# Attention heads with two sets of buffers, another order of issue, and the output transposes of a head moved into the next head

**Profiler page.** One profiled execution on the slowest core, in us unless ns is written; L12 is line 12 of the kernel. 1 busy time (PEld: TensorE's weight loads), 2 busy tenths in 40 slices (PEclk: granted clock), 3 DMA queues, 4 the chain that ended last, 5 costly groups with the idle time before them and its releaser, 6 DMA issues.

```text
span 3085.6 us, 34321 instructions; the slowest of 8 cores (3069.0 to 3085.6 us)
## 1 busy us (share of the span) xinstructions
PE 2410.5 (78%) x12560; PEld 1103.9 (36%) x12560; DVE 839.9 (27%) x2611; ACT 682.2 (22%) x1178; POOL 20.3 (1%) x27
## 2 busy tenths in 40 slices
PE   0646583374356337999999999999999999999995
PEld 0313231132123113443444444444444444444442
DVE  2402414424442441221222222222221222222223
ACT  2223332222222222211211211211212212212210
POOL 0000000000000000000000000000000000000000
PEclk9866585585567558999999999999999999999996
DMA  6040000000004003014015015014024024023014
GB/s 172 0 68 1 1 14 1 1 14 1 1 1 69 1 1 57 1 28 82 1 20 90 1 25 85 1 31 80 1 36 74 1 42 68 1 50 61 1 55 164
DMA packets 33508, 107.81 MB, mean 35 GB/s; under 512 B 1200, under 2 KB 1456, under 8 KB 32320
## 3 DMA queue, kind: packets, MB, share of 16 engines
q0 software_dynamic: 25616, 75.56, 15.1%
q1 hardware_dynamic: 7728, 30.05, 3.0%
HBM read 168.59 MB, written 8.39 MB: 57 GB/s over the span
## 4 chain that ended last, share of the span: by engine, by line
PE 75%; DVE 10%; ACT 6%; issue 5%; DMA 2%; another core or an unknown queue 1%; DVEq 0%; ACTq 0%; SPq 0%; POOL 0%; POOLq 0%
PE ps_y L779 29%; PE ps_m1a L748 15%; PE ps_m1b L748 15%; PE ps_s L389 5%; ACT ethead L471 2%; PE ps_s L670 2%; PE ps_a L568 2%; DVE attpre L609 1%; DVE attpre L619 1%; DVE tmpsb L615 1%; PE ps_s L464 1%; DMA y<-ybuf 1%; PE ps_lg L231 1%; PE ps_s L468 1%
## 5 line engine op out<-in xcount | busy, mean ns | idle before, releaser
L779 PE MATMUL ps_y<-h1g,w2sb 128*128 128x512 bf16 x4096 | 893.0, 379 | 0.0
L779 PEld LDWEIGHTS ps_y<-h1g,w2sb 128*128 128x128 bf16 x4096 | 398.1, 98 | 483.0 <-issue 7.3
L748 PE MATMUL ps_m1a<-xn_bf,w1sb 128*128 128x512 bf16 x2048 | 497.4, 387 | 2.4
L748 PE MATMUL ps_m1b<-xn_bf,w1sb 128*128 128x512 bf16 x2048 | 493.4, 385 | 0.0
L758 DVE TENSOR_TENSOR h1g<-h1t,gbc 128x512 bf16<-128x512 bf16 x512 | 217.8, 425 | 764.1 <-ACT h1t L755 764.1
L785 DVE TENSOR_TENSOR out_acc<-out_acc,ps_y 128x512 bf16<-128x512 bf16 x256 | 176.0, 687 | 709.3 <-PE ps_y L779 709.3
L755 ACT ACTIVATE h1t<-ps_m1a,b1sb 128x512 bf16<-128x512 f32 x256 | 175.9, 687 | 733.6 <-PE ps_m1a L748 733.6
L748 PEld LDWEIGHTS ps_m1b<-xn_bf,w1sb 128*128 128x128 bf16 x2048 | 203.5, 99 | 251.1 <-issue 16.9
L748 PEld LDWEIGHTS ps_m1a<-xn_bf,w1sb 128*128 128x128 bf16 x2048 | 201.4, 99 | 256.9 <-issue 26.6
L471 ACT ACTIVATE ethead<-ps_s 128x512 bf16<-128x512 f32 x256 | 138.9, 594 | 467.1 <-PE ps_s L468 466.6
L755 ACT ACTIVATE h1t<-ps_m1b,b1sb 128x512 bf16<-128x512 f32 x256 | 175.9, 687 | 277.3 <-PE ps_m1b L748 277.3
(11 more groups left out here) (114 smaller groups left out, 1442.2 us busy)
## 6 DMA issues: line engine op xcount, KB each, us to landing
w1sb<-w POOLq DMA_DIRECT2D x8, 4096.0 KB, 28.8
w2sb<-w POOLq DMA_DIRECT2D x8, 4096.0 KB, 29.3
x_tm<-x SPq DMA_DIRECT2D x4, 2048.0 KB, 45.5
y<-ybuf SPq DMA_DIRECT2D x16, 512.0 KB, 2.8
qsw<-qfm SPq DMA_DIRECT2D x8, 512.0 KB, 5.5
x2a<-x SPq DMA_DIRECT2D x1, 4096.0 KB, 16.1
x2b<-x SPq DMA_DIRECT2D x1, 4096.0 KB, 16.3
wqsb<-wqt POOLq DMA_DIRECT2D x1, 2048.0 KB, 19.9
```

What stands on the lines that cost most here:

```text
L748: t_mm = em.op("tensor", lambda t, hh=hh, kk=kk, tt=tt, bk=bk: t.matmul(bk[:, :], w1sb[:, kk, 128 * hh:128 * hh + 128], xn_bf[:, kk, SEG * ...
L779: t_mm = em.op("tensor", lambda t, dd=dd, hh=hh, slot=slot, e=e, bk=bk: t.matmul(bk[:, :], w2sb[:, hh, 128 * dd:128 * dd + 128], h1g[:, sl ...
```

**Timings so far.**

| what | value |
|---|---|
| time, median of 3 | 3084.4 us (lowest 3083.1) |
| profiled execution: its time | 3086.9 us |
| profiled execution: span of the slowest core | 3085.6 us |
| TensorE busy over the span | 2410.5 us (78%) |
| VectorE busy over the span | 839.9 us (27%) |
| ScalarE busy over the span | 682.2 us (22%) |
| 215 to 455 us (attention): TensorE, VectorE, ScalarE busy; granted clock | 162.8, 66.6, 81.5 us; 0.71 |
| 455 to 700 us (attention): the same | 122.0, 98.2, 60.7 us; 0.61 |
| 700 to 940 us (attention): the same | 107.3, 105.1, 57.5 us; 0.57 |
| 940 to 1190 us (attention): the same | 111.6, 98.0, 59.1 us; 0.58 |
| 1190 to 3085 us (experts, output): the same | 1836.3, 413.1, 370.6 us; 0.97 |

**Task.**

```python
def step(carry, seg):            # once per segment
    mem, z = carry
    q, k, v = seg
    sq = jax.nn.elu(q) + 1.0
    sk = jax.nn.elu(k) + 1.0
    z = z + sk.sum(axis=-2, keepdims=True)
    scores = jnp.einsum('bhsd,bhtd->bhst', q, k) * scale
    att_dot = jnp.einsum('bhst,bhtv->bhsv', jax.nn.softmax(scores, axis=-1), v)
    att_mem = jnp.einsum('bhsd,bhdv->bhsv', sq, mem) / jnp.einsum('bhsd,bhdv->bhsv', sq, z)
    mem = mem + jnp.einsum('bhsd,bhsv->bhdv', sk, v)
    att = gate * att_mem + (1.0 - gate) * att_dot
    y = att.reshape(B, SEG, H * DV) @ Wout.T
    return ((mem, z), y)
...
xn = _layernorm(x)
x = x + attention(xn) + experts(xn)
```

**Change tried.** All buffers of a head exist twice and heads alternate between the two sets. The elu of k and q is issued ahead of the scores, the pairs 0 and 2 of the scores come ahead of z, and the pairs 1 and 3 after the memory update, which itself moves ahead of softmax times v; the reciprocal of z and its broadcast follow them. The transposes of a head's result and the copies into `attfm` move into the next head, behind its score pairs 0 and 2; the last head of a segment does them at once. The waits for buffers in PSUM name their last readers one by one. The expert stage gets explicit waits for PSUM at its begin.

```diff
@@
-    ethead = sb(p2, "ethead", [128, 1, 4, SEG], BF16)
-    vperm = sb(p2, "vperm", [128, 1, 4, 72], BF16)
+    ethead = sb(p2, "ethead", [128, 2, 4, SEG], BF16)
+    vperm = sb(p2, "vperm", [128, 2, 4, 72], BF16)
...
+    def emit_up(par, th, t_comb):
+        nonlocal t_att_ev_last, t0_attfm_rd
+        t_aT = None
+        for pi in range(2):
+            t_aT = em.op("tensor", lambda t, pi=pi, par=par: t.transpose(
+                ps_t0[:, 256 + 128 * pi:384 + 128 * pi], attpre[:, par, 2 * pi:2 * pi + 2, :], idb[:, :]),
+                waits=tmax(t_comb, t_idb,
+                           t0_evac_rd if pi == 0 else None,
+                           t0_attfm_rd if pi == 0 else None),
+                inc="sp" if pi == 1 else None)
+        t_ev1 = em.op("vector", lambda v, th=th: v.tensor_copy(
+            attfm[:, 0:4, th:th + 32], ps_t0[:, 256:384].rearrange("p (c j) -> p c j", c=4)),
+            waits=tmax(t_aT, seg_tok.get("attfm_wout")), inc="sv")
+        t_ev2 = em.op("vector", lambda v, th=th: v.tensor_copy(
+            attfm[:, 4:CH, th:th + 32], ps_t0[:, 384:512].rearrange("p (c j) -> p c j", c=4)),
+            waits=tmax(t_aT, seg_tok.get("attfm_wout")), inc="sv")
+        t0_attfm_rd = tmax(t_ev1, t_ev2)
+        slot_cons[("attpre", par)] = t_aT
+        t_att_ev_last = tmax(t_ev1, t_ev2)
@@
-            par = 0
+            par = h % 2
@@ k/v transposes
-                        waits=tmax(t_src, t_idb, cons[bname]),
+                        waits=tmax(t_src, t_idb, t0_attfm_rd if b == 0 else t64_evac_rd),
@@ ahead of the elu
-            s_pair(0)
-            s_pair(2)
-            s_pair(1)
-            t_qsw_free = s_pair(3)
@@ behind the elu
+            s_pair(0)
+            t_qsw_free = s_pair(2)
+
+            if pend_up is not None:
+                emit_up(*pend_up)
+                pend_up = None
+
@@ behind z and the matmuls with mem_sb: the update of the memory (moved, unchanged), then
+            s_pair(1)
+            s_pair(3)
+
@@ first matmuls with mem_sb, broadcast of z, softmax times v
-                        waits=tmax(t_sqh, t_memsb, cons["a0"]), inc="sp")
+                        waits=tmax(t_sqh, t_memsb, a0_rd if uc == 0 else None), inc="sp")
...
-                        waits=tmax(t_S[tc_], t_vperm, cons["a0"] if first else None),
+                        waits=tmax(t_S[tc_], t_vperm, a0_rd if first else None),
@@ behind the combination
-            cons["a0"] = tmax(t_comb, t_rd, t_rm1, t_zbg)
-            cons["a64"] = tmax(t_comb, t_rm, cons["a64"])
-
-            t_aT = [None] * 2
-            for pi in range(2):
-                t_aT[pi] = em.op("tensor", lambda t, pi=pi, par=par: t.transpose(
-                    ps_t0[:, 256 + 128 * pi:384 + 128 * pi], attpre[:, par, 2 * pi:2 * pi + 2, :], idb[:, :]),
-                    waits=tmax(t_comb, cons["t0"]), inc="sp")
...
-            cons["t0"] = tmax(cons["t0"], t_ev1, t_ev2)
+            a0_rd = tmax(t_rd, *t_st1s)
+                a0_rd = tmax(a0_rd, t_rm1, t_zbg, st2ls[0], st2ls[1])
+                a64_rd = tmax(t_rm, st2ls[2], st2ls[3])
+
+            pend_up = (par, th, t_comb)
+            if h == H - 1 or not DEFER_UP:
+                emit_up(*pend_up)
+                pend_up = None
```

More of the change, by code:

```diff
@@ L24 @@
 NCORE = 8
+DEFER_UP = True
 ENGINES = ("tensor", "vector", "scalar", "gpsimd", "sync")
@@ L86, in build @@
     _lvl = int(_os.environ.get("P1B_LVL", "9"))
-    _nh = int(_os.environ.get("ATTN_NH", str(H)))
     _ns = int(_os.environ.get("ATTN_NS", str(NSEG)))
     _noqsw = bool(_os.environ.get("NOQSW"))
-    _alvl = int(_os.environ.get("ATTN_LVL", "9"))
     nc = bass.Bass("TRN2", target_bir_lowering=False)
@@ L324, in build @@
     attfm = sb(p2, "attfm", [128, CH, SEG], BF16)
-    ethead = sb(p2, "ethead", [128, 1, 4, SEG], BF16)
-    vperm = sb(p2, "vperm", [128, 1, 4, 72], BF16)
[L327 to L340, removed]
+    ethead = sb(p2, "ethead", [128, 2, 4, SEG], BF16)
+    vperm = sb(p2, "vperm", [128, 2, 4, 72], BF16)
+    kperm = sb(p2, "kperm", [128, 2, 4, DK], BF16)
+    skperm = sb(p2, "skperm", [128, 2, 4, DK], BF16)
+    sqh = sb(p2, "sqh", [128, 2, CH, 32], BF16)
+    elut = sb(p2, "elut", [128, 2, 256], BF16)
+    elue = sb(p2, "elue", [128, 2, 256], BF16)
+    attpre = sb(p2, "attpre", [128, 2, 4, DK], BF16)
+    tmpsb = sb(p2, "tmpsb", [128, 2, 4, DK], F32)
+    zbg = sb(p2, "zbg", [128, 2, DK], BF16)
+    ghz = sb(p2, "ghz", [33, 2, DK], BF16)
+    rz = sb(p2, "rz", [33, 2, DK], F32)
+    rdc = sb(p2, "rdc", [128, 2, 4], F32)
+    rmc = sb(p2, "rmc", [128, 2, 4], F32)
     p2p = contextlib.ExitStack()
@@ L362, in build @@
     t_vones = em.op("vector", lambda v: v.memset(vperm[:, :, :, 64:65], 1.0), inc="sv")
-    cons = {"s0": None, "s64": None, "t0": None, "t64": None, "a0": None, "a64": None,
-            "zat": None, "mem": None}
+    cons = {"s0": None, "s64": None, "mem": None}
     slot_cons = {}
+    t0_evac_rd = None
+    t64_evac_rd = None
+    t0_attfm_rd = None
+    zat_rd = None
+    a0_rd = None
+    a64_rd = None
     t_qfm_readers = None
@@ L378, in build @@
     t_wout = [None] * CH
+    t_att_ev_last = None
+    pend_up = None
[18 more added lines that the diff above has]
+        t_att_ev_last = tmax(t_ev1, t_ev2)
     for s in range(_ns):
@@ L419, in build @@
                              waits=[t_qkproj_done], inc="sg1", amt=16)
-        t_att_ev_last = None
-        for h in range(_nh):
-            par = 0
+        for h in range(H):
+            par = h % 2
+            p = par
             th = 32 * h
@@ L430, in build @@
                     cc4 = (c % 2) * 4
-                    bname = "t0" if b == 0 else "t64"
                     bk = ps_t0 if b == 0 else ps_t64
@@ L439, in build @@
             t_vpe = {}
-            for b, bname, bk, ci in ((0, "t0", ps_t0, 0), (64, "t64", ps_t64, 2)):
+            for b, bk, ci in ((0, ps_t0, 0), (64, ps_t64, 2)):
                 t_kpe[b] = em.op("vector", lambda v, par=par, ci=ci, bk=bk: v.tensor_copy(
@@ L446, in build @@
                     waits=tmax(tok_tr[("v", ci + 1)], slot_cons.get(("vperm", par)), t_vones), inc="sv")
-            cons["t0"] = tmax(t_kpe[0], t_vpe[0])
-            cons["t64"] = tmax(t_kpe[64], t_vpe[64])
+            t0_evac_rd = tmax(t_kpe[0], t_vpe[0])
+            t64_evac_rd = tmax(t_kpe[64], t_vpe[64])
             t_kperm = tmax(t_kpe[0], t_kpe[64])
             t_vperm = tmax(t_vpe[0], t_vpe[64])
[L452 to L476, removed]
-            s_pair(0)
-            s_pair(2)
-            s_pair(1)
-            t_qsw_free = s_pair(3)
             t_e0 = em.op("vector", lambda v, par=par: v.tensor_scalar_min(
@@ L505, in build, with s_pair @@
             t_qfm_readers = tmax(t_q0, t_sqh, t_qsw)
[L507 to L512, removed]
+            t_S = {}
+            def s_pair(tc_, h=h, par=par):
+                b = 0 if tc_ < 2 else 64
+                cc4 = (tc_ % 2) * 4
+                bname = "s0" if b == 0 else "s64"
+                bk = ps_s[0] if b == 0 else ps_s[1]
+                rhs_even = qfm if b == 0 else (qfm if _noqsw else qsw)
+                rhs_odd = (qfm if _noqsw else qsw) if b == 0 else qfm
+                em.op("tensor", lambda t, b=b, cc4=cc4, h=h, bk=bk, re_=rhs_even: t.matmul(
+                    bk[:, 0:256], kfm[b:b + 64, h, cc4:cc4 + 4, 0:32], re_[b:b + 64, h, 0:CH, 0:32],
+                    start=True, stop=False, skip_group_check=True),
+                    waits=tmax(t_kev, t_qev, t_qsw, cons[bname]))
+                t_Smm = em.op("tensor", lambda t, b=b, cc4=cc4, h=h, bk=bk, ro=rhs_odd: t.matmul(
+                    bk[:, 256:512], kfm[b:b + 64, h, cc4:cc4 + 4, 0:32], ro[b:b + 64, h, 0:CH, 0:32],
+                    start=False, stop=True, skip_group_check=True), inc="sp")
+                tE = em.op("scalar", lambda a, tc_=tc_, par=par, bk=bk: a.activation(
+                    ethead[:, par, tc_, :], bk[:, :], AF.Exp, scale=0.125),
+                    waits=tmax(t_Smm, slot_cons.get(("ethead", par))), inc="sa")
+                t_S[tc_] = tE
+                cons[bname] = tE
+                return t_Smm
+            s_pair(0)
[3 more added lines that the diff above has]
+                pend_up = None
             zpart = 0 if h < 8 else 32
@@ L521, in build @@
                     start=fz, stop=lz, skip_group_check=True),
[L522 to L526, removed]
+                    waits=tmax(t_skp, zat_rd if tc_ == 0 else None),
+                    inc="sp" if tc_ == 3 else None)
             t_NU0 = t_NU = t_memmm = None
@@ L537, in build @@
                         mem_sb[64:128, h, 0:65], start=(uc == 2), stop=(uc == 3), skip_group_check=True),
[L538 to L542, removed]
+                        waits=tmax(t_sqh, t_memsb, a64_rd if uc == 2 else None), inc="sp")
+            for tc_ in (0, 1, 2, 3):
+                t_memmm = em.op("tensor", lambda t, tc_=tc_, par=par, h=h,
```

(58 more changed lines are left out.)

**Forecast.** The prediction took a serial chain per attention head as the bound: 12.6 to 9.4 us gives about 140 us over 48 heads, the first segment some 20 us more, experts unchanged; 2,925 us, between 2,885 and 2,980.

**Effect.** New time over old: 0.9485, so faster.

The kernel with the change takes 2926.1 us (median; 2923.6 to 2926.5), the kernel before 3084.4 us: ratio 0.9485, 95% interval [0.9475, 0.9496], 158 us less.

A forecast was written before the change was run, and what follows sets the result against it.

The forecast's parts named there:

- a serial chain per head: Attention stage: TensorE is not the limit; a chain run once per head, 12.6 us after the first segment, sets the time.
- The period of a head: Attention heads: 12.6 to 9.4 us, about 140 us over 48 heads; first segment 8.1 to 6.6, some 20 us more.
- The expert stage stayed: Expert stage: claimed to stay at 1,895 us at a clock of 0.97.
- the new chain: Head after the first segment: combine 3.4, copies and minimum 0.9, elu exponentials 1.8, softmax exponentials 3.0, last matmuls 0.3; 9.4 us.
- the last four matmuls: End of a head's chain, softmax times V: the last four matmuls claimed to take 0.3 us.
- taking the result transposes off the chain: End of a head: transpose of the result leaves the chain, where it and its copies out took part of 1.1 us.
- running the next head's k/v transposes and first scores under the combine: Between heads: the next head's k/v transposes and first two score pairs run under VectorE's 3.4 us combine.
- the z reciprocal and its broadcast would run under the softmax exponentials: Late in a head: both overlap the exponentials; 2.0 us ran from the last elu exponential through them to the matmuls before.
- letting the softmax exponentials stand behind both elu exponentials: ScalarE's queue in a head: counted against the change; four softmax exponentials with score pairs between take 3.0 us of the chain.
- The rival: Attention heads: in-order queues keep the overlapped work serial, chain stays 12.6 us, about 3,085 us; chance 0.05 for within 2%.

**Why the prediction was right, and what in it was not.**

The main cause of the 158 us is that a head's result is transposed inside the next head instead of at its own end. TensorE works in the order of the text and waits at that transpose for VectorE's combine, 3.3 us a head before and still 3.1 us after; but now the next head's k/v transposes and first scores stand ahead of that wait, and no longer behind it and behind the copies out. With the order inside a head as before, two sets of buffers and this deferral the kernel took 2905.1 us; the same kernel without the deferral took 3085.0 us. In the new order inside a head the deferral is worth 3028.7 - 2926.1 = 103 us, and the new order without the deferral brings the other 56 us of the change (3085.0 to 3028.7 us).

1. That the stage is a serial chain per head, and that its length sets the time: right. The forecast was 2,925 us, the measured time 2926.1 us. The period of a head was forecast to fall from 12.6 to 9.4 us and in the first segment from 8.1 to 6.6 us; it fell from 12.73 to 9.75 us and from 8.15 to 6.85 us. That the totals agree within 1 us is in part luck: the heads gave 154 us where the forecast had about 160, and further microseconds came from outside the heads, which the forecast took as unchanged. The expert stage stayed, at 1891 and 1888 us and clock 0.97.

2. The terms of the new chain, read off the trace of one head: combine 3.40 us (forecast 3.4), k/v copies and minimum 0.82 (0.9), both elu exponentials from start to end 1.80 (1.8), from there to the end of the last softmax exponential 3.04 (3.0), from there to the end of the last four matmuls 0.54 (0.3), sum 9.60. The one term that was mis-sized is the last. The next head took 9.95 us, as its minimum started 0.3 us later behind the k/v copies; the mean is 9.75 us.

3. That taking the result transposes off the chain and running the next head's k/v transposes and first scores under the combine pays: right, but which of them pays depends on the order inside a head. In the old order with the deferral (2905.1 us), holding back the next head's k/v transposes, and with them scores and softmax exponentials, until the combine was done cost 134 us (3038.8 us); leaving them early but putting the result copies ahead of the next head's copies cost 50 us (2955.3 us). There the overlap is the larger part. In the new order no softmax exponential can run under the combine, as all four stand behind the elu exponentials. With the deferral undone in it, the way from the last add of the combine to the next head's k copy is 1.82 us instead of 0.15 us, about 1.2 us of the difference for the result transposes and copies and 0.5 us for the k/v transposes, while elu and softmax exponentials take 4.84 us in both; the first scores under the combine gain nothing there that these times show.

4. That the z reciprocal and its broadcast would run under the softmax exponentials: they do, but without slack. In the head that was read, twelve of the sixteen matmuls of softmax times V wait behind the broadcast and end at 652.14 us, the last softmax exponential ends at 652.10 us, and the last four matmuls start at 652.25 us. So a shorter path through the exponentials alone would gain about 0.1 us a head, an estimate from these three times. The forecast put this down as a gain, and beside the deferral the new order, of which it is a part, is none. It is bought by letting the softmax exponentials stand behind both elu exponentials. The sum had that cost in it, but not that the old order with the deferral hides all four exponentials under the combine, which leaves 9.48 us a head instead of 9.75, and 6.07 instead of 6.85 in the first segment. So the new order saves 56 us where the transposes are not deferred (3085.0 to 3028.7 us) and costs 21 us where they are (2905.1 to 2926.1 us).

5. The rival, that in-order queues keep the chain serial and the time at 3,085 us: it did not come. The deferred transposes do hold TensorE, 47.2 us over 15 heads, but only until the next head's k/v copies, and what stands behind them on TensorE, z, needs VectorE's elu anyway: TensorE waits for that once more, 17.4 us over the same heads.

6. The second set of buffers, which the forecast gave no term: it has none. With all heads on one set the kernel took 2926.4 us, and the two sets with the finer waits but neither deferral nor new order 3085.0 us, as before the change. The one wait for a buffer in the old chain, 0.6 us a head in which the k/v transposes waited for the copies out of the PSUM bank that they share with the result transposes, is not one that the second set removes. The Trainium skill (Perfetto Trace Analysis, Identifying Performance Opportunities) says that the same gap repeating on an engine can mean too few buffers. Here the gaps repeated in every head, and the two runs show that they came from the order of issue.

**What to carry to other kernels.**

Where engines run in order and wait for each other per iteration, an instruction that waits for the end of an iteration holds all later ones on its engine; put it into the next iteration, behind the work there that needs nothing of this one. It may wait there as long as before: what counts is what stands behind it. Look for the longest stretch in which one engine works alone (here the 3.4 us combine on VectorE), and see how much of the next iteration the other engines can do under it; with that in place, check an order that was worth something without it again. Before adding a second set of buffers, look whether a wait in the chain is for one of the buffers that would be doubled.

**What the runs showed of the hardware that was not expected.**

The reciprocal of z, one partition of 64 values, takes 0.54 us; a reciprocal of 16 values on each of 128 partitions takes 0.25 us (in the layer norm) and one of four values 0.18 us. That is 6 ns for each further value in a partition, from 4 to 16 and from 16 to 64; those of two values, 0.14 and 0.15 us, are shorter than this line would give. An add of 64 values in a partition takes 0.23 us and one of 512 values, with an operand in PSUM, 0.69 us, so 1 ns for each further value. The reciprocal of z lies on the chain before the change and in the kernel with the old order and the deferral, and on one of the two paths that end together in the changed kernel. The Trainium skill (VectorE: DVE Perf Modes, Walkthrough: the 8-slice pipeline in each mode) describes the reciprocal as an iterated divide with a repeat count of 8. These durations agree in that a further value costs more than in an add.
